# A graph layer's start reordered: x ahead of the edges in one queue, h rectified before its scale, dummies in three groups, blocks one half later

**Profiler page.** One profiled execution on the slowest core, in us unless ns is written; L12 is line 12 of the kernel. 1 busy time (PEld: TensorE's weight loads), 2 busy tenths in 40 slices (PEclk: granted clock), 3 DMA queues, 4 the chain that ended last, 5 costly groups with the idle time before them and its releaser, 6 DMA issues.

```text
span 254.9 us, 4101 instructions
## 1 busy us (share of the span) xinstructions
PE 238.4 (94%) x1697; PEld 195.6 (77%) x1697; DVE 177.5 (70%) x322; ACT 64.1 (25%) x86; POOL 21.8 (9%) x48
## 2 busy tenths in 40 slices
PE   6849996999899999999999999999999999999990
PEld 6838674777677787777878788787879999987860
DVE  1294469959568697679679969873917978945454
ACT  2164421240542402410210220242313543200000
POOL 5160000000000000000002002010301000022222
PEclk9967999999999999999999999999999999999996
DMA  6784203223300240000000000000630291001121
GB/s 170 201 268 118 82 0 84 85 85 83 90 0 3 67 149 38 1 0 7 1 3 7 0 3 5 3 0 5 201 131 0 72 295 43 4 0 40 50 70 40
DMA packets 10222, 15.95 MB, mean 63 GB/s; under 512 B 2901, under 2 KB 3401, under 8 KB 10200
## 3 DMA queue, kind: packets, MB, share of 16 engines
q1 hardware_dynamic: 9684, 15.39, 20.2%
q10 hardware_dynamic: 516, 0.26, 0.4%
HBM read 14.22 MB, written 1.28 MB: 61 GB/s over the span
## 4 chain that ended last, share of the span: by engine, by line
PE 86%; DVE 6%; DMA 4%; issue 1%; POOL 0%; ACTq 0%; POOLq 0%; DVEq 0%
PE ps L987 85%; DMA raw<-in_edge_weight 4%; PE ps L1059 1%; DVE x L773 1%; DVE small L606 1%; PE ps L994 1%; DVE ahead L645 1%; ACTq L476 0%; DVE eqp L696 0%; DVE pairs L684 0%; DVE pairs L681 0%; DVE wring L602 0%; DVE pairs L687 0%; POOL small L467 0%; DVE kw L708 0%
## 5 line engine op out<-in xcount | busy, mean ns | idle before, releaser
L987 PE MATMUL ps<-wring,hT 128*125 128x512 f32 x300 | 75.5, 405 | 5.2 <-DVE hT L619 2.3
L987 PEld LDWEIGHTS ps<-wring,hT 128*125 128x125 f32 x300 | 55.3, 189 | 20.6 <-issue 4.0
L987 PE MATMUL ps<-T_hi,AT_hi 125*125 125x512 f32 x100 | 40.3, 403 | 0.0
L987 PE MATMUL ps<-T_lo,AT_hi 125*125 125x512 f32 x100 | 39.4, 394 | 0.0
L696 DVE TENSOR_TENSOR eqp<-iota_p,pairs 128x1638 f16<-128x1638 f16 x25 | 25.1, 1004 | 1.6 <-PE ps L987 1.4
L987 PE MATMUL ps<-T_hi,AT_lo 125*125 125x512 f32 x100 | 26.0, 403 | 0.0
L987 PEld LDWEIGHTS ps<-kw,eqp 128*128 128x128 f16 x650 | 19.5, 97 | 6.5 <-issue 5.6
L511 ACT CAST AT_hi<-ps 128x1500 fp32r<-128x1500 f32 (+1 forms) x10 | 12.3, 1233 | 47.9 <-PE ps L987 47.6
L761 DVE TENSOR_TENSOR AT_lo<-ps,AT_hi 128x1500 fp32r<-128x1500 f32 (+1 forms) x10 | 14.6, 1459 | 11.8 <-ACT AT_hi L511 11.8
L987 PE MATMUL ps<-kw,eqp 128*128 128x40 f16 (+1 forms) x650 | 22.0, 190 | 0.3 <-issue 0.3
L987 PEld LDWEIGHTS ps<-T_lo,AT_hi 125*125 125x125 f32 x100 | 18.6, 186 | 4.2
(11 more groups left out here) (123 smaller groups left out, 291.8 us busy)
## 6 DMA issues: line engine op xcount, KB each, us to landing
stage<-in_L_gnn_W_rel SPq DMA_DIRECT2D x8, 512.0 KB, 3.6
stage<-in_L_gnn_W_ffn SPq DMA_DIRECT2D x8, 512.0 KB, 3.9
x<-in_x SPq DMA_DIRECT2D x5, 224.0 KB
x_again<-in_x SPq DMA_DIRECT2D x5, 224.0 KB
out<-ybuf SPq DMA_DIRECT2D x5, 224.0 KB
stage<-in_L_gnn_W_self SPq DMA_DIRECT2D x2, 512.0 KB, 7.5
g_bc<-in_L_gnn_ln_g SPq DMA_DIRECT2D x2, 256.0 KB, 6.0
b_bc<-in_L_gnn_ln_b SPq DMA_DIRECT2D x2, 256.0 KB, 6.8
```

The lines of the kernel that those rows point to most:

```text
L987: return nc.tensor.matmul(o, l, r, start=start, stop=stop, skip_group_check=True)
```

**Old kernel.**

| | us |
|---|---|
| median of 3 runs | 256.49 |
| lowest, highest | 255.42, 256.73 |
| the profiled execution | 256.68 |
| its span, first to last instruction | 254.9 |
| PE busy | 238.4 |
| VectorE busy | 177.5 |
| ScalarE busy | 64.1 |
| GpSimd busy | 21.8 |

**Computes.**

```python
h = maximum(layernorm(x), 0)                      # no gain, no bias
xs = h[src]
total_msg = sum over r of (xs @ W_rel[r] + b_rel[r]) * where(edge_type == r, edge_weight, 0)[:, None]
agg = segment_sum(total_msg, dst) / maximum(segment_sum(edge_weight, dst), 1)[:, None]
x1 = layernorm(h + (h @ W_self + b_self + agg)) * ln1_g + ln1_b
ffn = gelu(x1 @ W_ffn1 + b_ffn1) @ W_ffn2 + b_ffn2
out = x + layernorm(x1 + ffn) * ln2_g + ln2_b
```

**Change tried.**

- SP loads x 0 to 2, unit 0, x 3 and 4, unit 1, then all four edge fields, then unit 2. ACT issues no DMA any more.
- h is relu(x - mean), without 1/sqrt(var + eps). The scale of a row passes through a product, so it is applied behind it: in `T_high`, `T_low` and `self_bias`. rstd is made once for all blocks on POOL, at its list's end of the start, and is waited for by the first `T_high` and by `self_bias`.
- DVE does statistics, aggregate and negation of each row block as it comes (`row_mean`), and the low parts of hT between them, ahead of all work on edges.
- PE's dummies are in groups of 10, 3 and 2. The first products are cut: `product_hi` (four matmuls, which need the high part of W alone) and `product_lo` (two, which need its low part). Inside the high one the low part of hT is waited for behind two matmuls. Every later product has its matmuls in this order, too.
- WSUM comes inside unit 1; the picks come in unit 2 instead of unit 1; block 0 comes behind unit 3 instead of 2, block 1 behind unit 4 instead of 3. T's low parts of relation 0 come ahead of block 1 on DVE.
- POOL writes `ones` first, and `brel_raw` behind `ident`.

```diff
-    WARM = 28
+    WARM = [10, 3, 2]
...
-            load_x(0)
-            load_x(1)
+            for c in range(3):
+                load_x(c)
             load(0)
-            for c in range(2, NT):
+            for c in range(3, NT):
                 load_x(c)
+            load(1)
             sp.wait_ge(tails, 1)
-            for f, vec in ((0, src), (2, etype)):
+            for f, vec, signal in ((1, dst, dst_in), (3, ew.bitcast(I32), w_in), (0, src, src_in), (2, etype, src_in)):
...
-            load(1)
             load(2)
...
+            pool.wait_ge(xmean, NT)
+            link(g.tensor_scalar(var_e, mv[:, :, 1], EPS, None, ALU.add))
+            g.tensor_tensor(rstd, var_e, mhalf, ALU.pow).then_inc(xrstd, 1)
...
             def h_of(c):
-                a.activation(x1[0:TN, c, :], x1[0:TN, c, :], ACT.Relu, scale=rstd[0:TN, c:c + 1],
-                             bias=nmr[0:TN, c:c + 1]).then_inc(h_act, 1)
+
+                act.wait_ge(xmean, c + 1)
+                a.activation(x1[0:TN, c, :], x1[0:TN, c, :], ACT.Relu,
+                             bias=nm[0:TN, c:c + 1]).then_inc(h_act, 1)
...
             def T_high(r, s):
                 act.wait_ge(T_ps, NT * r + s + 1)
-                a.copy(T_hi[0:TN, r, s, :], ps[0:TN, s, :]).then_inc(T_a, 1)
+                if r == 0 and s == 0:
+                    act.wait_ge(xrstd, 1)
+                a.mul(T_hi[0:TN, r, s, :], ps[0:TN, s, :], rstd[0:TN, s:s + 1]).then_inc(T_a, 1)
...
+            def row_mean(c):
+                link(row_stats(c))
+                link(v.bn_aggr(mv[0:TN, c, :], stats[0:TN, c, :]))
+                v.tensor_scalar(nm[0:TN, c:c + 1], mv[0:TN, c, 0:1], -1.0, None, ALU.mult).then_inc(xmean, 1)
...
-                v.tensor_tensor(T_lo[0:TN, r, s, :], ps[0:TN, s, :], f32(T_hi[0:TN, r, s, :]),
-                                ALU.subtract).then_inc(T_b, 1)
+                v.scalar_tensor_tensor(out=T_lo[0:TN, r, s, :], in0=ps[0:TN, s, :], scalar=rstd[0:TN, s:s + 1],
+                                       in1=f32(T_hi[0:TN, r, s, :]), op0=ALU.mult,
+                                       op1=ALU.subtract).then_inc(T_b, 1)
...
+                dve.wait_ge(xrstd, 1)
+                link(v.scalar_tensor_tensor(out=x1[0:TN, c, :], in0=x1[0:TN, c, :], scalar=rstd[0:TN, c:c + 1],
+                                            in1=bself_bc[0:TN, :], op0=ALU.mult, op1=ALU.add))
...
+            def product_hi(u, s):
 
                 half, w = u % 2, wring[:, u % WRING, :, :, :]
                 if s == 0:
-                    pe.wait_ge(w_lo, u + 1)
+                    pe.wait_ge(w_hi, u + 1)
                 if u == 0:
-                    pe.wait_ge(hT_b, s + 1)
+                    pe.wait_ge(hT_a, s + 1)
...
                 for k in range(2):
-                    hi, lo = hT_all[:, half, 0, k, s, :], hT_all[:, half, 1, k, s, :]
-                    mm(o, hi, w[:, 0, k, :], half == 0 and k == 0)
-                    mm(o, lo, w[:, 0, k, :], False)
-                    i = mm(o, hi, w[:, 1, k, :], False, half == 1 and k == 1)
+                    mm(ps[0:TN, s, :], hT_all[:, half, 0, k, s, :], w[:, 0, k, :], half == 0 and k == 0)
+                if u == 0:
+                    pe.wait_ge(hT_b, s + 1)
+                for k in range(2):
+                    mm(ps[0:TN, s, :], hT_all[:, half, 1, k, s, :], w[:, 0, k, :], False)
+
+            def product_lo(u, s):
+
+                half, w = u % 2, wring[:, u % WRING, :, :, :]
+                if s == 0:
+                    pe.wait_ge(w_lo, u + 1)
+                for k in range(2):
+                    i = mm(ps[0:TN, s, :], hT_all[:, half, 0, k, s, :], w[:, 1, k, :], False, half == 1 and k == 1)
                 return i
...
-            relation_half(2)
+            unit_product(2, 3)
+            unit_product(2, 4).then_inc(unit_done, 1)
+            relation_half(3)
             pe.wait_ge(keyed, 1)
             pe.wait_ge(w_pairs, 1)
             build(0)
             pe.wait_ge(viol, 1)
             mm(COUNT, ones[:, :], vsum, True, True).then_inc(vcnt, 1)
-            relation_half(3)
+            relation_half(4)
             build(1)
-
-            relation_half(4)
```

More of the change, by code:

```diff
@@ L149, in gnn_layer @@
     rstd = small[:, 40:45]
-    nmr = small[:, 45:50]
+    nm = small[:, 45:50]
     mhalf = small[:, 50:55]
@@ L421, in _ @@
             g = nc.gpsimd
+            g.memset(ones[:, :], 1.0).then_inc(blk_iotas, 1)
             g.memset(raw[:, 1, EC:EW], FAR)
@@ L437, in _ @@
             g.memset(wid[:, :].rearrange("p (b j) -> p b j", j=SL)[:, :, SL - 1:SL], float(SLOT_COLS[-1][1] - SLOT_COLS[-1][0]))
[L439 to L446, removed]
             link(g.memset(eqp[:, :, :, OW:P], 0.0))
@@ L472, in _ @@
             a = nc.scalar
[L473 to L477, removed]
             def high_part(u):
@@ L625, in _ @@
             v.memset(f32(sum_ones[SUM_ROWS[2]:P, :]), 0.0)
-            i = row_stats(0)
+            row_mean(0)
+            row_mean(1)
+            row_mean(2)
+            hT_low(0)
+            row_mean(3)
+            hT_low(1)
+            low_part(0)
+            hT_low(2)
+            row_mean(4)
+            hT_low(3)
+            hT_low(4)
             dve.wait_ge(dst_in, 16 * 2)
@@ L668, in _ @@
                                    in1=DF[0:TN, 2, 0:EW], op0=ALU.mult, op1=ALU.subtract).then_inc(w_low_in, 1)
-            low_part(1)
+            for c in range(2, NT):
+                self_add(c)
+            low_part(3)
             v.memset(vsum, 0.0)
@@ L819, in _ @@
             build(0)
-            for c in range(2, NT):
-                self_add(c)
-            low_part(3)
             link(v.tensor_tensor(inside[0:EK, :], drt[0:EK, :], wid[0:EK, :], ALU.is_lt))
@@ L827, in _ @@
             v.tensor_reduce(vsum[0:EK, 0:1], inside[0:EK, :], AX.X, ALU.add).then_inc(viol, 1)
+            low_part(4)
+            for t in range(NT):
+                T_low(0, t)
             build(1)
@@ L847, in block @@
                         general(n, LAST.index(i))
-                for t in range(NT):
-                    T_low(0, t)
                 block(2)
@@ L1100, in _ @@
             pe.wait_ge(blk_iotas, 1)
-            for _ in range(WARM):
-                mm(ps[:, 0, 0:P], ones[:, :], ones[:, :], True, True)
-            pe.wait_ge(wmax_in, 1)
-            mm(WSUM, ones[0:TN, :], wmax, True, True).then_inc(wsum_ps, 1)
+            dummies(WARM[0])
             pe.wait_ge(blk_iotas, 2)
@@ L1107, in _ @@
             turn_h(1)
-            unit_product(0, 0)
+            dummies(WARM[1])
+            product_hi(0, 0)
             turn_h(2)
-            unit_product(0, 1)
+            dummies(WARM[2])
+            product_hi(0, 1)
+            product_lo(0, 0)
             turn_h(3)
+            product_lo(0, 1)
             unit_product(0, 2)
@@ L1117, in _, with relation_half @@
             unit_product(1, 1).then_inc(self_ps, 1)
+            pe.wait_ge(wmax_in, 1)
+            mm(WSUM, ones[0:TN, :], wmax, True, True).then_inc(wsum_ps, 1)
+            unit_product(1, 2).then_inc(self_ps, 1)
+            unit_product(1, 3).then_inc(self_ps, 1)
+            unit_product(1, 4).then_inc(self_ps, 1)
+            def relation_half(u):
+                for s in range(NT):
+                    i = unit_product(u, s)
+                    if u % 2:
+                        i.then_inc(T_ps, 1)
+                if u % 2 == 0:
+                    i.then_inc(unit_done, 1)
             def pick(o, f, s0, s1):
@@ L1123, in pick @@
                 return i
+            for s in range(3):
+                unit_product(2, s)
             pe.wait_ge(hT_b, NT)
```

86 lines of the change are left out of this document (26 added, 60 removed).

**Predicted.** PE bounds the kernel, but until 17.77 edge weights and VectorE do. Start 9.0, clock 2.0 and wait before 40.26 1.9, less 0.7, give 12.2 us; 256.68 - 12.2 = 244.5, range 242.5 to 248.5.

**Outcome.** The edit saved 2.5% of the run time.

The changed kernel takes 249.65 us (median of 4 runs, 248.63 to 250.61) against 255.99 (4 runs, 255.42 to 256.73) of the kernel before beside it: ratio 0.975, 95% interval 0.971 to 0.979. That is faster, by 6.3 us where 12.2 were forecast; 244.5 was expected and the range ended at 248.5. The profiled execution took 250.39.

A forecast was written before the change was run, and what follows sets the result against it.

The forecast's parts named there:

- 0.83 at the branch, which stays: PE's idle time before 67.67 behind its branch, 0.83 us, carried over unchanged into the forecast's sum.
- Removing the weights from the path: Kernel's front: first product no longer behind the edge weights' load (9.43 us); start earlier, worth 9.0 us.
- The 1.94 idle before 40.26: PE's wait for the self products' add on VectorE, behind the keys; forecast to go, worth 1.9 us.
- 1.4 us of small gaps: Small PE gaps between the first product and the first T x A product, carried over as 1.4 us.
- First product 8.8: Kernel's front: first product starts at 8.8 instead of 17.77, with the first W half down at 7.3.
- rival C: Loads or VectorE late: first W half at 9.5 gives 246.5, VectorE's slack used up 245.5 to 247.5; chance 0.18.
- Clock up by 7 to 8: PE's clock, counted from the dummies' start at 1.2, is up at 7 to 8; clock gain 2.0 us.
- Products run fast from the start: First products run at the full clock; if low until 13, PE loses 2.2 us, and 0.4 at the start.
- rival B: Clock stays or falls low under the first products: 246.5 to 249.5 us; chance 0.25.
- VectorE's slack of 1 us at block 2: Behind the picks, VectorE has block 2 ready about 1 us before PE wants it; bounds 0 and 3 us.
- D: Rival, slower: edge fields late, src down at 49.3, PE waits 20 us at the picks: 264.5; chance 0.03.
- E: Rival: another wait of PE, such as block 2's or the flag's, takes the whole shift: 256.5; chance 0.02.

**Why the prediction was wrong, point by point.**

**The step that failed is "0.83 at the branch, which stays".** It read the idle time before 67.67 as what the branch costs, and so as a constant. The branch takes 3.3 to 3.8 us in every kernel whose taken arm stands behind the other one, and before, half 4's products covered all of it but 0.29. The 0.83 isn't at the branch itself: work starts again 3.7 us behind the branch's end, there is a packet of code at 65, and the idle time goes with the swap. It looks like the same thing as the 2.72 us above. The change's last point, "block 1 behind unit 4", took the cover away. The sum had it among moves with one answer, and asked only whether VectorE would be in time. Against the kernel before it cost 2.8 us of idle time (3.91 for 0.29 + 0.83) and 1.5 at the low clock; against the sum, which had 0.83, it is 3.1 and 1.5. Swapping the arms, which takes VectorE's jump away too, gains 5.1 us at the branch. What would have shown it is the row of the branch's own line; PE's busy rows don't hold the sequencer's instructions.

The Trainium skill has the parts of it: "Advanced Engine Details and Errata", Control Flow Timing, gives about 108 ns for a compare-and-branch, and its ISA Cache section says that code is held in lines of 16 KB, 256 instructions. The 86 ns here are near the first and the packets of 0.017 MB agree with the second. The 3.6 us of a taken jump stand in neither, and by the first alone the branch would have been free.

**Removing the weights from the path: right.** The first product no longer waits for them, and undoing that costs 7.5 us. The 1.94 idle before 40.26 is gone. With the jump away, the first T x A product is at 91.52 (92.6 forecast) and the time is 243.75 (244.5 forecast). That is close in part by luck: this start was 1.0 us later than forecast, and the 1.4 us of small gaps, which the sum carried over from the kernel before without saying what they were, did not come.

**First product 8.8: it was 10.23,** and 9.11 to 10.50 over the versions with the new start. The dates of x 0 to 2 were right, the W half's was not: 9.12 instead of 7.3. The rate was not lower than assumed: 218 GB/s over the first 9.12 us, so 1.99 MB had moved when W landed, where the three row blocks and W are 1.29. The other 0.7 MB were loads that stand behind W in the queue. They ran beside W, and not behind it. That is nearly rival C's 9.5, and 1.4 us.

**Clock up by 7 to 8: earlier still** (the transposes at 5.67 take 0.62 us; later ones take 0.59 at full and 1.03 at half clock). **"Products run fast from the start": wrong** in the profiled execution, by 1.6 us. So rival B happened too, in a smaller form: the clock fell at about 10.7 and was back at 14.1; it was not low from the start until 13 or 18. The rule of the Trainium skill that the forecast set beside B ("TensorE: Matmul & The Clock Gate", Part 4, transposes don't count) is neither shown nor refuted, as the fall also follows 1.90 us of plain idle time, and went with it.

**VectorE's slack of 1 us at block 2: right only without its jump.** With swapped arms block 2's `kw` was ready 0.5 us before PE had done block 1 (51.1 and 51.6). In the changed kernel it came 2.3 us after (55.84 and 53.5), as VectorE was idle for 3.16 us behind its own branch, which the forecast didn't have either. T's high part took 0.688 us and its low part 0.748 (0.81 and 0.751 allowed), h 0.722: the sum stayed with 0.81, the 0.71 set beside it was nearer. Hidden, as said; none of them was run by itself.

**D and E: no.** No wait for src is in the trace, and the shift at the first T x A product (6.3) is found at the end (6.3). Two of the prediction's own signs of being wrong came true, a first product after 10 and a granted 0.50 over the first products. But B and C as they came (1.6 and 1.4 us) would have given 247.5, inside the range. The branch (3.1 and 1.5) took the time out of it, and no rival had named it.

**What to carry to other kernels.**

A jump over the other arm's code took TensorE's sequencer 3.3 to 4.0 us here, and only queued long products hid it. Before moving work around a branch, read the sequencer's instruction by its line and count what is queued ahead of it: 30 matmuls of 512 columns covered all but 0.29 us of it, 18 all but 0.7, 26 matmuls of 0.028 us didn't. Better, put the arm that is usually taken directly behind the branch, and let the jump over the other arm fall where the queue is full.

When an idle time is read as "stays", ask what ends it. If two queued things could, the smaller remainder says nothing about the price.

**What was not expected of the hardware.**

- A taken jump on PE takes 3.34 to 3.99 us (14 profiles), a branch that falls through 0.086 us. VectorE stood idle 3.16 us behind its jump and 0.33 with swapped arms, though its branch instruction shows 0.072.
- Code arrives by DMA, in packets that the profile shows. In three places one of them stands in or just ahead of an idle time of PE: from the packets at 54.8, 65.4 and 179.2 to PE's next work are 2.3 to 2.7 us. Three dummies fewer in the program text brought in an idle time of 2.72 us, and putting them back elsewhere took it out (one profile each).
- The sequencer was about 3 us ahead of long products (60.3 against the end of half 4 at 63.7) and not at all ahead of short ones (53.7 against 53.5).
- The granted clock under the first products fell to 0.50 for about 3.4 us in five of the six profiles in which PE had been idle for 1.8 to 2.4 us, and in none of the three with 0.5 to 1.3. In the old load order it fell for 6.4 us with 0.19 us of idle time just ahead of the first product.
